# Attention layers of a graph network: VectorE alternates maxima and logit passes, and ScalarE gives the first bias pass of a run before the exponentials

**Profiler page.** How to read it: one execution, slowest core, us unless ns; L and a number is a source line. 1 busy time by engine, 2 the same in 40 slices (tenths; PEclk the granted TensorE clock), 3 DMA queues, 4 the chain that set the end, 5 groups by cost and what they waited for, 6 DMA issues and landing times. The chain is left out here.

```text
span 7191.2 us, 64611 instructions
## 1 busy us (share of the span) xinstructions
PE 4317.6 (60%) x22933; PEld 2404.9 (33%) x22934; DVE 4262.1 (59%) x4520; ACT 2864.3 (40%) x3853; POOL 3458.5 (48%) x2713
## 2 busy tenths in 40 slices
PE   2111111111418888838888568888869997878885
PEld 1111111111314444524444334444432222555553
DVE  1434443233578888588887588886568986222223
ACT  1000000001527777547777367776065553111111
POOL 1888888885048840078800288400000002777773
PEclk6555555555558999979999789999959987555555
DMA  9122222224973332043322233331602211222222
GB/s 320 1 6 17 20 15 7 0 0 94 404 273 109 109 100 83 28 131 111 107 93 63 79 98 110 103 99 32 229 2 83 73 61 40 54 54 54 54 54 31
DMA packets 382138, 611.57 MB, mean 85 GB/s; under 512 B 170973, under 2 KB 248827, under 8 KB 377726
## 3 DMA queue, kind: packets, MB, share of 16 engines
q1 hardware_dynamic: 203886, 536.47, 22.1%
q0 software_dynamic: 174720, 69.73, 8.5%
q10 hardware_dynamic: 3216, 1.23, 0.1%
HBM read 451.86 MB, written 155.36 MB: 84 GB/s over the span
## 5 line engine op out<-in xcount | busy, mean ns | idle before, releaser
L314 POOL DMA_INDIRECT counts<-plcell_add,plcell_slot x806 | 1306.8, 1621 | 430.9 <-issue 234.6
L1539 POOL DMA_INDIRECT emxg<-xtab,emsrc x832 | 792.1, 952 | 264.9 <-issue 252.8
L330 PE MATMUL plrows<-ident,plcell 128*128 128x128 f32 x806 | 186.1, 422 | 945.3 <-DVE plsame L389 944.6
L397 DVE TENSOR_REDUCE plnlow<-plsame 128x13 f32<-128x1664 bf16 x62 | 117.0, 1888 | 1029.3 <-DMA counts<-plcell_add,plcell_slot 1029.2
L1530 POOL IOTA emlocal_id<- 128x128 f32 x1 | 0.2, 237 | 1453.7 <-POOLq L1064 1453.7
L652 ACT ACT_TABLE_LOAD x1 | 1.3, 1283 | 1702.9 <-PE mtps L639 1702.9
L1595 DVE TENSOR_TENSOR emmsg<-emps_m,emxg 128x384 f32<-128x384 f32 x208 | 115.9, 557 | 814.2 <-DMA emxg<-xtab,emsrc 809.2
L1633 PE MATMUL emps_a<-emmsg,emsame 128*128 128x96 f32 x1664 | 455.2, 453 | 148.7 <-DVE emsame L1591 130.8
L1633 PEld LDWEIGHTS emps_a<-emmsg,emsame 128*128 128x128 f32 x1664 | 404.5, 311 | 382.1 <-issue 378.7
L1054 PE MATMUL ga0psE<-ident,ga0logit 128*128 128x128 f32 x2500 | 380.8, 294 | 239.3 <-DVE ga0logit L934 217.7
L1054 PE MATMUL ga1psE<-ident,ga1logit 128*128 128x128 f32 x2500 | 383.9, 296 | 226.7 <-DVE ga1logit L934 204.3
(11 more groups left out here) (330 smaller groups left out, 9864.7 us busy)
## 6 DMA issues: line engine op xcount, KB each, us to landing
counts<-plzeros SPq DMA_DIRECT2D x32, 1250.0 KB, 32.7
mthalf<-counts SPq DMA_DIRECT2D x50, 800.0 KB, 13.7
turned_counts<-mtflipped SPq DMA_DIRECT2D x25, 1600.0 KB, 12.9
log_counts<-mtlogs SPq DMA_DIRECT2D x25, 1600.0 KB
ga0near<-log_counts SPq DMA_DIRECT2D x50, 800.0 KB
ga1near<-log_counts SPq DMA_DIRECT2D x50, 800.0 KB
ga2near<-log_counts SPq DMA_DIRECT2D x50, 800.0 KB
ginhalf<-counts SPq DMA_DIRECT2D x50, 800.0 KB, 7.6
```

The lines of the kernel that those rows point to most:

```text
L314: nc.gpsimd.indirect_dma_start(counts[t % 2][:, :], bass.IndirectOffsetOnAxis(ap=cell_slot[:, g % 2, j:j + 1], axis=0), cell_add[:, g % 2, ...
L330: last = nc.tensor.transpose(rows[:, j * P:(j + 1) * P], cell[:, g * G + j:g * G + j + 1].to_broadcast([P, P]), ident[:])
L397: step(nc.vector.reduce_sum(nlow[:], same[:], axis=AX.X))
L1539: nc.gpsimd.indirect_dma_start(xg[:, h, t, :], None, xtab[:, :], bass.IndirectOffsetOnAxis(ap=src[:, h, t:t + 1], axis=0)).then_inc(gather ...
```

**Timings so far.**

| what | value |
|---|---|
| time, median of 3 runs | 7171.28 us (7170.61 to 7202.53) |
| profiled execution's own time | 7192.96 us |
| its span | 7191.2 us |
| TensorE matmul busy | 4317.6 us, 60% |
| VectorE busy | 4262.1 us, 59% |
| ScalarE busy | 2864.3 us, 40% |
| GpSimd busy | 3458.5 us, 48% |
| logit transposes of layer 1 (the second), first and last | 3157.9 and 4018.0 us |

**Task.**

```python
def _gat_layer(x, src, dst, W, a_src, a_dst, b):
    h = (x @ W).reshape(N, H, C)                       # H = 4 heads, C = 24
    alpha_s = einsum('nhc,hc->nh', h, a_src)
    alpha_d = einsum('nhc,hc->nh', h, a_dst)
    e = leaky_relu(alpha_s[src] + alpha_d[dst], 0.2)
    m = segment_max(e, dst)
    ex = exp(e - m[dst])
    den = segment_sum(ex, dst)
    alpha = ex / (den[dst] + 1e-16)
    return segment_sum(h[src] * alpha[:, :, None], dst).reshape(N, H * C) + b
for l in range(3):
    x = relu(_gat_layer(x, src, dst, W[l], att_src[l], att_dst[l], bias[l]))
```

**Modification.** The order of work on VectorE no longer follows the units. In each run it issues, for each of the five parts, one maximum of the next block (while the run has any left; 4 in each of the first seven runs, 3 in the next four, none in the twelfth), then in the last block its own bias pass, and then the logit pass. The output of the block before comes after the second part of a block's first run; it came with the fifth unit. On ScalarE the bias pass of the next run is issued ahead of the exponential of its unit and not behind it, at units 0, 1, 3, 5, 6 in place of 0, 1, 3, 4, 5. The queue order of the `near` loads (the data of the maxima) is sorted by the first unit of a run, not by the unit of the maximum.

```diff
-        BIAS_AT = (0, 1, 3, 4, 5)
-        MASK_AT = (1, 2, 4, 5, 6)
+        BIAS_AT = (0, 1, 3, 5, 6)
+        MAX_IN_RUN = (4, 4, 4, 4, 4, 4, 4, 3, 3, 3, 3, 0)
...
-        COLUMNS_AT = UNITS - RUN_TILES[-1] - 2
-        max_at = [n * COLUMNS_AT // MAXIMA for n in range(MAXIMA)]
+        max_run = [k for k, count in enumerate(MAX_IN_RUN) for _ in range(count)]
...
-                    when = ... (j - 1) * UNITS + (max_at[n - 1] if q else 0)
+                    when = ... first_unit[(j - 1) * RUNS + (max_run[n - 1] if q else 0)]
...
 VectorE
-                for u, (r, t) in enumerate(units):
-                    j, c, h = runs[r]
-                    w = u - j * UNITS
-                    if j + 1 < NB:
-                        for n in range(MAXIMA):
-                            if max_at[n] == w:
-                                maximum(j + 1, n)
-                        if w == COLUMNS_AT:
-                            columns(j + 1)
-                    if r + 1 < len(runs):
-                        for q in range(BT):
-                            if t == BIAS_AT[q] and q in dve_tiles(r + 1):
-                                add_bias(r + 1, q)
-                            if t == MASK_AT[q]:
-                                finish_logit(r + 1, q)
-                    if j and w == LAG + 1:
-                        output(j - 1)
+                for r, (j, c, h) in enumerate(runs):
+                    run = r - j * RUNS
+                    ahead = [n for n in range(MAXIMA) if max_run[n] == run] if j + 1 < NB else []
+                    for q in range(BT):
+                        if q < len(ahead):
+                            maximum(j + 1, ahead[q])
+                        if r + 1 < len(runs):
+                            if q < len(dve_tiles(r + 1)):
+                                add_bias(r + 1, dve_tiles(r + 1)[q])
+                            finish_logit(r + 1, q)
+                        if run == 0 and j and q == 1:
+                            output(j - 1)
+                    if run == RUNS - 2 and j + 1 < NB:
+                        columns(j + 1)
 ScalarE
                 for u, (r, t) in enumerate(units):
                     j, c, h = runs[r]
+                    if r + 1 < len(runs):
+                        for q in act_tiles(r + 1):
+                            if t == BIAS_AT[q]:
+                                add_bias(r + 1, q)
                     act.wait_ge(turned, u + 1)
                     ...exponential of unit u...
-                    if r + 1 < len(runs):
-                        for q in act_tiles(r + 1):
-                            if t == BIAS_AT[q]:
-                                add_bias(r + 1, q)
```

More of the change, by code:

```diff
@@ L808, in gat_attend @@
             act_count.append(act_count[-1] + len(act_tiles(r)))
-        COLUMNS_AT = UNITS - RUN_TILES[-1] - 2
-        max_at = [n * COLUMNS_AT // MAXIMA for n in range(MAXIMA)]
+        max_run = [k for k, count in enumerate(MAX_IN_RUN) for _ in range(count)]
+        assert len(max_run) == MAXIMA
         logit = sb("logit", [P, 2, BT, RW_MAX])
@@ L850, in gat_attend @@
                     free = j * MAXIMA + n if q else (j - 1) * MAXIMA + 2 * HEADS * (BT - 1) + HEADS * f + HEADS
-                    when = -1 + (8 * q + 4 * f) / 100 if j == 0 else (j - 1) * UNITS + (max_at[n - 1] if q else 0)
+                    when = -1 + (8 * q + 4 * f) / 100 if j == 0 else first_unit[(j - 1) * RUNS + (max_run[n - 1] if q else 0)]
                     loads.append((when, 0, ("near", j, q, f, max(free, 0))))
```

**Estimate beforehand.** VectorE's order of work was taken to set the pace in blocks with maxima. Savings of 47 us per attention layer, 141 in three, less 15, gave 7045 us as likeliest, 8 in 10 between 6995 and 7125.

**Outcome.** The edit saved 3.8% of the run time.

The changed kernel took 6906.69 us (median of 8 runs, 6902.52 to 6915.92) against 7182.58 us before (8 runs; the forecast started from the first three of them, 7171.28 us): ratio 0.9615, 95% interval 0.9599 to 0.9632. It is 276 us faster, more than twice the 126 us forecast and outside the forecast range of 6995 to 7125 us. Nearly all of it lies in the three attention layers. From first to last logit transpose they took 764.6, 763.4 and 764.6 us, against 856.2, 860.1 and 856.5 us before: 280 us less, where the whole span fell by 282.9 us (7191.2 to 6908.3).

The account below looks back on a forecast made before the run.

Parts of the forecast that it names:

- VectorE sets the pace where it has maxima to take: Blocks with maxima: VectorE busy 148.94 of 173 us, more than TensorE's 141.87 and ScalarE's 130.09, so its order sets the pace.
- TensorE waits for that 204.3 us per layer: Attention layers: a run cannot start until VectorE finishes its five logit parts; TensorE waits 204.3 us per layer for that.
- Its 24 us of idle time: Block with maxima: VectorE's idle time in 173 us, taken as what can be won.
- About 8 us: Block with maxima: VectorE idle time expected to stay as some waits for late bias passes.
- about 9 us saved: Each block with maxima: about 9 of VectorE's 24 us idle saved, 36 us in four blocks.
- 5 for the run without maxima: Run without maxima: VectorE has some 6.4 us of work in about 12, so 5 us idle stays.
- 2 for the earlier output: Block with maxima: the output that now stands early must wait, so 2 us of idle time stays.
- 47 forecast: Gain per attention layer: 36 us from four blocks and 11 from the last; 141 us in three layers.
- The last block 166 to 155 us: Last block of a layer: two early bias passes take it from 166 to about 155 us, saving 11.
- The bound of 149.75 us: Last block of a layer: TensorE needs at most 149.75 us of its 166.
- 15 us off for a low clock and late matrix loads: Off the gain: 15 us for bias passes late at low TensorE clock, and matrix loads queued behind loads of the maxima.
- The strongest way to the slower side: Late mask loads lose 2 us net in each of 15 chunks per layer: 90 us, about 7260 us; slower by over 0.5%: 0.05.

**Why the prediction was wrong: the waits were the right ones, their gain was put at less than half.**

The main cause of the measured outcome: on ScalarE the first three bias passes of a run are now each issued ahead of an exponential, which has to wait for TensorE's transposes, and not behind it, so VectorE, which sets the pace, no longer stands idle for them. ScalarE's new order alone took the kernel to 0.9642 of its time, of 0.9615 for the whole change; with only the first pass moved it was 0.9871, with the first two 0.9793. In the middle attention layer VectorE's waits for bias passes fell from 139.5 to 32.9 us, and the layer from 860.1 to 763.4 us.

- **VectorE sets the pace where it has maxima to take: right.** Cut into real blocks, it was busy 150.8 to 155.3 us of 177 to 182, and is now busy 150.6 to 154.8 of 155 to 162. Its work stayed, its idle time went.
- **"TensorE waits for that 204.3 us per layer": misread, with no effect on the sum.** 94 us of it is the start of the layer, when no logits exist and no order of bias passes can help. The rest, 110 us, fell to 69 us.
- **"Its 24 us of idle time" per block: slightly too small, and the blocks were cut wrongly.** The forecast took its figures from equal stretches of 173 us. The ends of the real blocks give 179.9, 182.0, 177.3, 177.1 and 146.8 us. The four with maxima had 25 to 27 us of idle time. The last one took 150.6 us from its first to its last logit transpose (3867.5 to 4018.0), not 166.
- **"About 8 us" of idle time kept for late bias passes, and so "about 9 us saved" per block with maxima: the step that failed.** The blocks became 19 to 22 us shorter. The forecast left 15 us of idle time standing in each: 5 for the run without maxima, 2 for the earlier output, 8 for late bias passes. The first two were about right for three of the four blocks: the run without maxima has 4.3 to 4.9 us of waits (0.5 in the fourth), and the output waits 1.1 us (2.3 in the last block). The 8 us were not there: outside the run without maxima, VectorE's waits for bias passes are 5.1 us in all four blocks together, 1.3 us per block. Idle time of all kinds is now 4 to 8 us per block. Most of this comes from ScalarE's order, which alone left 6 to 12 us; the new order of maxima and passes took away the rest. In the middle layer the four blocks account for some 44 of the 50 us by which its gain was forecast too small (97 us measured, 47 forecast).
- **"The last block 166 to 155 us": 146.5 to 129.9 us, measured between kept outputs** (97 of its 100 units). That is 16.6 us in place of 11, and it ends near TensorE's 126.81 us busy. The bound of 149.75 us was TensorE's busy time over a stretch of 173 us that included the end of the block before. Here either half of the change is enough: ScalarE's order alone took this block to 132.4 us, VectorE's alone to 131.2 us.
- **"15 us off for a low clock and late matrix loads": mostly the wrong sign.** ScalarE's wait for matrix loads is real but small, 8.5 us in the middle layer. The granted TensorE clock, 0.89 to 0.92 in the four blocks before, is 0.94 to 0.98 after, while TensorE waited less for logits. TensorE's busy time in the layer fell from 713.6 to 674.4 us with the same matmuls. This is no second gain in the blocks where VectorE sets the pace: they became shorter by what VectorE's idle time lost.
- **The strongest way to the slower side, late loads at each chunk's start costing more than the order gains: did not happen.** Three layers of about 8.5 us of waiting on ScalarE are far from the 90 us net loss it needed. But the mechanism exists: with each maximum issued behind its logit pass and not ahead of it, the kernel took 7037.73 us, and ScalarE waited 25.1 us in the middle layer for matrix loads that stood in the queue behind loads of the maxima.
- **Which half of the change matters.** The prediction valued both together, and on ScalarE it spoke of the first bias pass, and of two early ones in the last block; the third was needed too. With ScalarE's new order alone the kernel took 6936.51 us, with VectorE's alone 7077.3 us. The place of the maximum is worth little against the old order (6906.69 us against 6936.51 us), but it can be made worse: the 7037.73 us above. Of the 39 us of waits for bias passes that this added to the middle layer, 21 us stand where matrix loads came late, and 18 us elsewhere.

**What to carry to other kernels.**

When an engine with an in-order queue stands at a wait, look at what is behind that wait: work that needs nothing from it and that the pace-setting engine waits for belongs ahead of it. Move the whole series of such steps, since moving one shifts a good part of the wait to the next: with one, two and three bias passes moved, the ratio was 0.9871, 0.9793 and 0.9642. Cut the stretches of a busy-time table at real stage ends before you take idle time from it, and do not reserve idle time for "late" steps without following one of them through the timeline. When a step that frees a buffer is moved later, look also at which loads stand in the queue behind the load into that buffer.

**What the runs showed that I had not expected.**

- Part of the stall was paid for twice. After a wait of 3.11 us for VectorE, five transposes of the kernel before took 1.33 us and the eight value matmuls behind them 2.35 us, where 0.77 and 1.27 us are usual at full clock. From 3442.3 to 3448.2 us the granted clock was 0.50, the lower of its two levels (1.2 of 2.4 GHz); TensorE had stood idle for 3.11 us up to 3442.27:

```profile
3442.27 1.33 PE L1054 MATMUL ga1psE<-ident,ga1logit 128*128 128x128 f32 x5 [3.11 <-DVE ga1logit L934]
3443.53 2.35 PE L1041 MATMUL ga1psO<-ga1prob,hx 128*32 128x320 f32 x8
...
3450.74 1.27 PE L1041 MATMUL ga1psO<-ga1prob,hx 128*32 128x320 f32 x8
```

  Over the whole block the granted clock is 0.89. Slow transposes delay the exponentials, and in the old order also the bias passes behind them; in the new order the first bias pass no longer hangs on them. The Trainium skill, page "TensorE: Matmul & The Clock Gate", section "Part 1: The HAM clock gate (the "warmup" mystery)", says that the throttled state is the default and activity lifts it. The trace agrees in so far as the clock fell to 0.50 after that stall and rose again as TensorE worked on (0.97 from 3448.3 to 3452.0 us), and 0.98 was granted in the changed kernel's fourth block, where TensorE is busy 133.32 of 154.70 us.
- The place of a maximum, a step with no part in the wait itself, made 0.0165 of the time between ahead of its logit pass and behind it. A filler of 1.84 us ahead of a wait covers part of it. But over half of the added waits, 21 of 39 us in the middle layer, stand where a later maximum had also held back matrix loads.
- The third bias pass, moved past one exponential of 0.79 us, was worth more than the second: the ratio went from 0.9793 to 0.9642, where the second had given 0.9871 to 0.9793. Most of it shows as 34.5 us less waiting in the middle layer.
